# The first eight blocks of two expert stages: weights and rows loaded in turn

### Which function is being tuned?

```python
x = L0_attn_x
x = _layernorm(x + _L0_attn_ref(x, W))
x = _layernorm(x + _L0_ffn_ref(x, ...))    # routed: one of 8 experts, 128 -> 512 -> 128, relu
x = _layernorm(x + _L1_attn_ref(x, ...))   # 16 heads
x = _layernorm(x + _L1_ffn_ref(x, ...))    # two layers: windowed attention and gated ffn
x = _layernorm(x + _L2_attn_ref(x, ...))
x = _layernorm(x + _L2_ffn_ref(x, ...))
x = _layernorm(x + _L3_attn_ref(x, ...))
x = _layernorm(x + _L3_ffn_ref(x, ...))    # routed, below
# the last one:
shared = _expert(x, Wg_s, Wu_s, Wd_s)      # silu(x @ Wg.T) * (x @ Wu.T) @ Wd.T, width 256
probs = jax.nn.sigmoid(jnp.einsum('bsh,eh->bse', x, Wr) + rb)
scores, idx = jax.lax.top_k(probs, 2)
cw = (jax.nn.one_hot(idx, 8) * scores[..., None]).sum(-2)
out = shared
for e in range(8):
    out = out + cw[..., e:e + 1] * _expert(x, Wg[e], Wu[e], Wd[e])
```

### What does the change do?

At the start of each routed stage the loads of blocks 0 to 7 are issued in the order w0, w1, x0, w2, x1, ..., w7, x6, x7, where they were w0 to w7 and then x0 to x7. The waits inside `load_w` and `load_x`, the loads of later blocks and the other engines are as they were.

```diff
             def blocks(first, many):
                 for n in range(first, first + WB):
                     load_w(n)
-                for n in range(first, first + XB):
-                    load_x(n)
+                    if n > first:
+                        load_x(n - 1)
+                load_x(first + WB - 1)
                 for n in range(first, first + many):
                     store_y(n)
                     if n + WB < first + many:
```

### What does the profiler show before the change?

The page is one execution under the profiler, slowest core; times in us unless marked ns, Lnnn a source line. Parts: engine busy times, 40 slices in busy tenths (PEclk is TensorE's granted clock), DMA queues, the critical chain, the costliest instruction groups (busy, mean ns, idle before and its releaser), DMA issues.

```text
span 2057.6 us, 28189 instructions
## 1 busy us (share of the span) xinstructions
PE 1523.2 (74%) x9958; PEld 1215.1 (59%) x9958; DVE 1009.7 (49%) x3000; ACT 861.1 (42%) x2466; POOL 399.4 (19%) x388
## 2 busy tenths in 40 slices
PE   5493969679777686887969668798686977977650
PEld 5382747567566474765656547575574756755650
DVE  4533565741546556523455765325556574144224
ACT  1131545643515455454324645434164564351220
POOL 2303050410011414100020441000205041001015
PEclk7696879889988888989969888899788988998895
DMA  8373000000000000000000000000000000000661
GB/s 347 119 230 142 1 1 1 1 1 1 0 2 10 1 1 1 1 1 0 1 11 1 1 1 1 1 1 1 11 1 1 1 1 1 1 1 31 207 179 55
DMA packets 36075, 70.48 MB, mean 34 GB/s; under 512 B 4960, under 2 KB 25056, under 8 KB 34912
## 3 DMA queue, kind: packets, MB, share of 16 engines
q1 hardware_dynamic: 32864, 62.39, 8.9%
q0 software_dynamic: 3072, 6.30, 0.9%
HBM read 49.40 MB, written 19.27 MB: 33 GB/s over the span
## 4 chain that ended last, share of the span: by engine, by line
PE 54%; DVE 21%; ACT 8%; issue 6%; POOL 4%; SPq 3%; DMA 3%; DVEq 0%; POOLq 0%; ACTq 0%
PE P L604 49%; DVE scr L489 3%; DMA scr<-rows 2%; PE P L856 2%; POOL scr L2238 1%; ACT opr L1290 1%; ACT scr L1391 1%; DVE tiny L1775 1%; DVE scr L1840 1%; PE P L838 1%; POOL rstd L2247 1%; DVE scr L1825 1%; DVE stats L1714 1%; DVE xall L1726 1%; SPq L559 1%
## 5 line engine op out<-in xcount | busy, mean ns | idle before, releaser
L604 PE MATMUL P<-scr 128*128 128x64 f32 (+4 forms) x2112 | 264.2, 341 | 11.8 <-ACT scr L1391 8.2
L604 PE MATMUL P<-opr 128*128 128x256 f32 (+1 forms) x896 | 204.8, 326 | 53.6 <-ACT opr L1297 26.8
L604 PE MATMUL P<-scr,resident 128*128 128x256 f32 (+2 forms) x1200 | 237.0, 354 | 0.3
L2247 POOL TENSOR_TENSOR rstd<-ve,const 128x2 f32<-128x2 f32 x64 | 45.7, 714 | 972.1 <-DVE ve L1720 962.0
L604 PEld LDWEIGHTS P<-scr 128*128 128x128 f32 (+2 forms) x2112 | 182.8, 152 | 62.5 <-issue 12.7
L604 PEld LDWEIGHTS P<-scr,resident 128*128 128x128 f32 (+1 forms) x1200 | 203.4, 200 | 25.1 <-issue 1.9
L604 PEld LDWEIGHTS P<-opr 128*128 128x128 f32 x896 | 156.1, 215 | 99.4 <-issue 77.4
L1857 DVE CUSTOM_DVE_ANT_0 scr<-P,const,tiny 128x128 f32<-128x128 f32 (+1 forms) x256 | 94.2, 415 | 96.1 <-PE P L604 95.7
L1353 ACT ACTIVATE scr<-scr,tiny 128x128 f32<-128x128 f32 (+1 forms) x256 | 113.8, 445 | 62.8 <-DVE tiny L1857 62.3
L604 PE MATMUL P<-resident,shT 128*128 128x512 f32 x192 | 109.6, 722 | 32.5 <-DVE scr L1825 19.4
L604 PE MATMUL P<-opr,constr 128*128 128x256 f32 x512 | 110.7, 313 | 29.8 <-DVE scr L1766 29.2
(11 more groups left out here) (233 smaller groups left out, 2804.1 us busy)
## 6 DMA issues: line engine op xcount, KB each, us to landing
resident<-in_l SPq DMA_DIRECT2D x39, 384.0 KB, 3.0
resident<-in_l SPq DMA_DIRECT2D x23, 578.0 KB, 3.7
rows<-resident SPq DMA_DIRECT2D x4, 2688.0 KB, 29.6
scr<-rows SPq DMA_DIRECT2D x62, 64.0 KB, 3.8
rows<-scr SPq DMA_DIRECT2D x62, 64.0 KB, 3.5
resident<-in_l SPq DMA_DIRECT2D x1, 3114.0 KB, 11.1
resident<-in_l SPq DMA_DIRECT2D x1, 2816.0 KB, 18.3
small<-in_small SPq DMA_DIRECT2D x1, 2588.0 KB, 14.5
```

The source lines that it names most:

```text
L604: return pe.matmul(out_, lhsT, rhs, start=start, stop=stop)
L2247: g.tensor_tensor(rstd[s][:, :], ve[s][:, :], C("mhalf", 0, 2), ALU.pow).then_inc(rstd_ready[s], 1)
```

### How fast was the old version?

| what | value |
|---|---|
| time, 3 runs | 2056.18 us (2054.99 to 2057.73) |
| profiled execution | 2059.59 us, span 2057.6 us |
| TensorE busy | 1523.2 us (74%) |
| VectorE, ScalarE, GpSimd busy | 1009.7, 861.1, 399.4 us |
| first stage: first weight load issued, first and second store issued | 87.95, 111.43, 113.63 us |
| first stage: last load of rows issued | 144.67 us |
| second stage: first weight load, first load of rows, first store issued | 1897.86, 1906.81, 1916.50 us |
| weight load to landing, median, 578 KB and 384 KB | 3.7, 3.0 us |
| load of rows to landing, median | 3.8 us |

### Did it help?

Run time stayed within half a per cent, down by 0.37%.

| what | before | changed |
|---|---|---|
| time, 8 runs each | 2057.33 us (2054.99 to 2060.76) | 2049.59 us (2046.39 to 2052.91) |
| ratio | | 0.9963 (95% interval 0.9952 to 0.9974) |
| profiled execution, span | 2059.59, 2057.6 us | 2050.86, 2048.8 us |
| TensorE busy | 1523.2 us (74%) | 1519.2 us (74%) |
| first stage: first weight load, first store, last load of rows | 87.95, 111.43, 144.67 us | 88.18, 108.05, 142.05 us |

The changed kernel was faster by 7.7 us.

A forecast was written before the change was run, and what follows sets the result against it. The prediction took SP's queue to set the pace in both block stages, so each stage shifts with its first store: 2056.2 - 5.9 (first stage) + 0 (second stage) = 2050.3 us, range 2046.5 to 2055.

The forecast's parts named there:

- A stage shifts by as much as its first store: Both block stages: SP's queue, 2.20 us a round, sets the pace; 15 rounds follow the first store, 31 in the second.
- The first store of the first stage moves by 5.9 us: First stage: the first store moves from 111.43 to about 105.5, as scatter and first rows no longer follow eight weight loads.
- The scatter's end was put at 93.8: First stage: with two weight loads before it, the scatter ends at 93.8 instead of 96.62.
- the rows of block 2 were given 4 us: First stage: block 2's rows, issued at 97.3, land at 101.3; about 4 us later, at 105.3, block 0 leaves.
- the 105.5 of the forecast: First stage: the forecast time of the first store, about 105.5 instead of 111.43.
- 11.3 us were reckoned: SP's queue from first rows to first store: 6 x 1.2 + 7 x 0.55 + 0.3 = 11.3 us.
- Nothing gained in the second stage: Second stage: scatter lands at 1905.3, first rows go at 1906.8, first store stays at 1916.6; gain 0.
- 2050.3 us in all: Whole kernel: 2056.2 - 5.9 + 0 = 2050.3 us; faster by over 0.2% given 0.66, within 0.2% 0.26, slower 0.08.

The follow-up runs named there:

- changed, second trace: The changed kernel once more, unchanged, timed in more rounds on another chip against the kernel before: 2052.29 us, ratio 0.9994 (0.9984 to 1.0003).
- changed, with a pause: The changed kernel with one more GpSimd power of 128x9 between the first stage's gather and the layers: 2047.08 us, ratio 0.9956 (0.9939 to 0.9974).
- changed, scatter first: The changed kernel with the wait for the first stage's scatter moved ahead of the first weight load: 2052.65 us, ratio 0.9981 (0.9972 to 0.9991).

### Why the time fell, and where the prediction was right and wrong

**The main cause.** In the first routed stage the first rows stood behind 4.6 MB of weights (eight loads of 578 KB) in the DMA engines. The time to landing of these loads grew from 3.9 us for the first to 8.3 us for the eighth. The rows of block 0, issued next, at 96.80 us, landed 0.3 us behind that eighth load, 8.05 us after their issue, and TensorE could begin no block before. With weights and rows in turn, only the weights of blocks 0 to 3 stand before the rows of block 2, the last that the first store needs; those landed 4.93 us after their issue, and the first store came 3.6 us sooner. In the old order, with five of the eight weight loads cut to 64 KB, the first rows landed in 1.8 us and the first store came 6.2 us sooner, with no load's issue moved by more than 0.2 us: the bytes were what held it. The Trainium skill (DMA: Bandwidth & Descriptors, Queues, rings and completion order) says that each DMA engine consumes the descriptors of one issuing engine's ring in order; the 8.05 and 1.8 us agree. Of the 7.7 us by which the kernel was faster, the loads account for about 4 by the traces; the rest is taken up below.

All eight traces, one of each kernel and two of the changed one, in us. The small load is the one that SP issues last ahead of the first stage's weights, at 83.46 in the kernel before; the first norm is GpSimd's first instruction of the layers behind the first stage, and the time from it to the next norm is the stretch.

| kernel | small load to first store | small load to first norm | that norm to the next | second stage: first weight load to first store | first weight load to last norm |
|---|---|---|---|---|---|
| before | 27.97 | 94.70 | 85.01 | 18.64 | 150.86 |
| second stage alone in turn | 27.31 | 95.19 | 80.73 | 17.71 | 149.58 |
| narrow weights, old order | 21.73 | 90.52 | 82.69 | 19.01 | 151.36 |
| changed | 24.36 | 91.97 | 81.04 | 17.75 | 148.63 |
| changed, second trace | 23.90 | 92.75 | 83.05 | 17.73 | 150.76 |
| first stage alone in turn | 23.57 | 90.21 | 83.02 | 18.54 | 150.54 |
| changed, with a pause | 23.80 | 91.40 (without the 1.84) | 82.33 | 17.73 | 149.81 |
| changed, scatter first | 24.62 | 90.69 | 84.87 | 17.81 | 151.64 |

*A stage shifts by as much as its first store, since SP's queue sets the pace behind it.* Right on the average. In turn (four traces, without the one that waits for the scatter first) the first store comes 23.9 us behind the small load's issue against 27.6 in the two of the full old order, 3.7 us sooner, and the layers' first norm 3.4 us sooner (91.6 against 95.0). From trace to trace it is loose: from the first store to the first norm it was 66.1 to 68.9 us. Where the first store came 6.2 us sooner, with the narrow weights, the norm came 4.2 us sooner. The difference lies in single issues of SP's queue that take 1.1 to 1.5 us where 0.4 is usual: the two traces without any, the kernel before among them, have 66.1 and 66.7 us, the four with one 66.6 to 67.9, and the two with two, the narrow weights among them, 68.8 and 68.9. Why an issue takes so long now and then isn't shown.

*The first store of the first stage moves by 5.9 us, as its rows and its scatter no longer stand behind eight weight loads.* The mechanism was right, the size too large: 3.6 us in the pair of traces (27.97 against 24.36 behind the small load), 3.7 by the means. Two terms were mis-sized. The scatter's end was put at 93.8, 3.15 us after the last issue, beside scatters of the second stage that had landed in 2.5 us; with two weight loads of 578 KB beside it, it took 4.54 us and ended at 95.4. Free of them it took 2.22 us. And the rows of block 2 were given 4 us and took 4.93. With 0.2 us of later start these two make up the 2.5 us by which the first store (108.05) came behind the 105.5 of the forecast. The rest held: for the 13 other loads behind the first rows 11.3 us were reckoned, and the queue was free 11.4 us behind them (107.0 - 95.58).

*Nothing gained in the second stage.* Wrong by 1 us. The step that failed is the scatter's end there, reckoned as the 0.96 us of its last issue plus 2.5 us to landing: in the profile the time to landing runs from the start of the issue, so the 0.96 was counted twice. In the changed kernel the last DMA of the scatter started at 1895.31 and landed 2.24 us later, and the first rows went 6.4 us behind the first weight load where 7.4 had been reckoned. The first store comes 17.7 to 17.8 us behind the first weight load in all five traces in turn, 18.5 to 19.0 in the three of the old order. At the stage's end the means differ by 0.8 us (150.1 against 150.9), but the traces in turn alone spread over 3 us there, so that this part of the gain isn't shown to reach the end.

*2050.3 us in all.* That the 2049.59 us lie so close by is luck in part: the first stage gave some 2 us less than forecast, and about 3.5 us came for a reason that was not given. The stages bring 3.4 + 0.8 = 4.2 us by the means of the traces, a ratio of 0.998. The first comparison showed 7.7 us, the second, on another chip, 2.5 us by its medians and a ratio of 0.9994 (0.9984 to 1.0003); neither interval holds 0.998. What lies on top in the pair of traces is the stretch behind the layers' first norm: 85.01 against 81.04 us. It goes with TensorE's granted clock and not with the loads. With loads in turn in the second stage alone, and the first as before, the stretch took 80.73 us at a mean granted clock of 0.88, where the kernel before had 85.01 at 0.82. Over three traces of the old first stage it averages 82.8, over five in turn 82.9 us.

What stays open is the size of the whole. The first stage alone in turn gave 0.9986 (0.9976 to 0.9996), the second alone 0.9995 (0.9986 to 1.0005, not clear of nothing); together that is about 4 us and agrees with the traces. Why one comparison showed 7.7 us and the other 1.2 (by the ratio) to 2.5 us is settled only in part. The clock goes with it: the changed kernel's eight runs of the first comparison were granted 0.8582 on the mean, its eleven of the second 0.8567, at medians of 2049.59 and 2052.29 us, and within each group of runs whose clocks are known the time falls by 0.7 to 1.6 us per 0.001 of clock. What sets the clock from run to run isn't shown.

### What carries over to other kernels?

A small load that releases the first work should not be issued behind several large ones whose data is needed later, even if the large ones are issued in time that is otherwise idle: look at the time to landing (here 8.05 us against 1.80), not at the issue. Where one queue sets the pace of a stage, a sooner first turn of that queue moves the whole stage: 3.7 us at the first store were 3.4 at the layers' first norm on the average, give or take 1.4 us in a single trace. A gain of some microseconds in 2050 is better read stage by stage over several traces than from one pair, since here a stretch that nothing had touched moved by 4 us.

### What did the runs show that was not expected?

Weight loads slow an indirect scatter that runs beside them. The last DMA of the first stage's scatter took 2.22 us to landing with no load ahead of it, 4.54 with two of 578 KB, 5.97 with three ahead and five behind. With those five cut to 64 KB it still took 5.71, so it is mainly the loads ahead that count. In the second stage, with two of 384 KB ahead (changed kernel), it took 2.24 us, no more than with none, and with four ahead (kernel before) 4.45. The Trainium skill (DMA: Bandwidth & Descriptors, Queues, rings and completion order) says that each DMA engine takes turns between the queue rows that have work; that fits a scatter slowed by loads of another queue, but no run here tests it apart.

The 85 us behind the first stage took anything from 80.73 to 85.01 us at a mean granted clock of 0.88 to 0.82, with the same 600 matmuls. After a gather of some 20 us in which TensorE has next to nothing to do, the granted clock stands at 0.50 (1.2 of 2.4 GHz; 176 to 184 us in the kernel before), and in the two traces that were compared it rises and falls at different places of the work. The 1503.8 us of layers behind it, in contrast, agree within 0.2 us in seven of eight traces. The eighth, with one more GpSimd instruction ahead of the layers, took 1497.28 us there at 0.88 instead of 0.87, and the median of its four runs is the lowest of all (2047.08 us). The granted clock shows where: one part with 600 matmuls took 79.42 us at 0.88 where the changed kernel took 82.76 at 0.82. No run here explains why.
